# Dense products opened and closed at separate beats, redrawn tables of beats, and late loads as items of the tables

**Profile.** How to read it: one execution, slowest core, us unless ns; L and a number is a source line. 1 busy time by engine, 2 the same in 40 slices (tenths; PEclk the granted TensorE clock), 3 DMA queues, 4 the chain that set the end, 5 groups by cost and what they waited for, 6 DMA issues and landing times.

```text
span 1156.4 us, 20170 instructions
## 1 busy us (share of the span) xinstructions
PE 1046.7 (91%) x7104; PEld 635.0 (55%) x7104; DVE 774.6 (67%) x1898; ACT 606.8 (52%) x1154; POOL 452.5 (39%) x818
## 2 busy tenths in 40 slices
PE   5677979899999999999999999999999988898867
PEld 2243545546466646675466646675566545564535
DVE  3466757577786778767876778767866786565223
ACT  2134545455755467545754576546754574356422
POOL 5213352545543354435443544435542433225120
PEclk9778989899999999999999999999999999999989
DMA  5994456336513732446333542365142411500000
GB/s 170 117 129 64 118 96 96 61 55 93 84 40 50 108 56 48 78 70 84 66 66 51 80 76 46 66 92 77 47 80 52 48 55 38 66 11 2 13 6 18
DMA packets 58007, 77.28 MB, mean 67 GB/s; under 512 B 11813, under 2 KB 32373, under 8 KB 57846
## 3 DMA queue, kind: packets, MB, share of 16 engines
q1 hardware_dynamic: 57908, 76.00, 39.7%
HBM read 17.45 MB, written 4.19 MB: 19 GB/s over the span
## 4 chain that ended last, share of the span: by engine, by line
PE 62%; ACT 9%; DMA 8%; DVE 8%; SPq 6%; issue 5%; POOL 2%; DVEq 0%; ACTq 0%; POOLq 0%
PE dense L553 16%; PE dense L559 15%; PE pv_out L633 10%; PE scores L619 8%; SPq L518 5%; PE max_scores L599 5%; DMA q_stack<-parts_q 4%; PE max_scores L602 3%; DVE row_max L837 3%; PE dense L547 3%; DMA k_stack<-parts_k 2%; ACT probs L726 2%; DMA q_stack<-max_rows 2%; ACT inner L752 1%; PE dense L656 1%
## 5 line engine op out<-in xcount | busy, mean ns | idle before, releaser
L726 ACT ACTIVATE probs<-scores 128x512 f32<-128x512 f32 (+3 forms) x768 | 382.1, 531 | 288.8 <-PE scores L619 284.2
L837 DVE TENSOR_REDUCE row_max<-max_scores 128x1 f32<-128x512 f32 (+6 forms) x1024 | 446.8, 482 | 126.1 <-PE max_scores L602 124.7
L1005 POOL TENSOR_SCALAR_AFFINE_SELECT probs<-probs 128x256 f32<-128x256 f32 x512 | 219.7, 450 | 411.4 <-ACT probs L726 409.4
L619 PE MATMUL scores<-q_stack,k_stack 101*128 101x512 bf16 (+6 forms) x1024 | 270.3, 306 | 33.2 <-ACT probs L726 18.6
L599 PE MATMUL max_scores<-k_stack,q_stack 99*128 99x384 bf16 (+5 forms) x768 | 215.6, 281 | 19.0 <-DVE row_max L837 11.0
L602 PE MATMUL max_scores<-k_stack,q_stack 127*128 127x128 bf16 (+2 forms) x1024 | 186.2, 223 | 0.0
L633 PE MATMUL pv_out<-probs,v_ones 128*32 128x512 f32 (+6 forms) x2048 | 169.7, 449 | 0.0
L619 PEld LDWEIGHTS scores<-q_stack,k_stack 101*128 101x128 bf16 x1024 | 89.7, 98 | 79.6 <-ACT probs L726 37.9
L599 PEld LDWEIGHTS max_scores<-k_stack,q_stack 99*128 99x128 bf16 x768 | 76.1, 99 | 95.7 <-issue 47.2
L602 PEld LDWEIGHTS max_scores<-k_stack,q_stack 127*128 127x128 bf16 x1024 | 92.7, 100 | 64.8 <-issue 35.5
L559 PE MATMUL dense<-mlp_w,inner 128*128 128x256 f32 x512 | 122.8, 388 | 5.6 <-DVE inner L916 3.5
(11 more groups left out here) (86 smaller groups left out, 1193.1 us busy)
## 6 DMA issues: line engine op xcount, KB each, us to landing
q_stack<-parts_q SPq DMA_DIRECT2D x192, 128.0 KB
k_stack<-parts_k SPq DMA_DIRECT2D x192, 128.0 KB, 4.8
x_in<-in_x SPq DMA_DIRECT2D x8, 512.0 KB, 4.1
x_in<-in_ctx SPq DMA_DIRECT2D x8, 512.0 KB, 8.2
hidden<-in_x SPq DMA_DIRECT2D x8, 512.0 KB, 4.9
out_y<-hidden SPq DMA_DIRECT2D x32, 128.0 KB, 1.7
k_stack<-inner SPq DMA_DIRECT2D x6, 208.0 KB
q_stack<-max_rows SPq DMA_DIRECT2D x64, 8.0 KB
```

The lines of the kernel that those rows point to most:

```text
L619: last = pe.matmul(scores[:, part % EXP_BANKS, c0:c0 + w], keys[0:KALL, head, kb * P:(kb + 1) * P], queries[0:KALL, head, q0:T], start=Tru ...
L726: nc.scalar.activation(probs[:, head % (2 * GH), c0:c0 + w], scores[:, part % EXP_BANKS, 0:w], ACT.Exp, scale=SCALE).then_inc(exp_done, 1)
L837: last = nc.vector.tensor_reduce(row_max[:, g % 2, c:c + 1], max_scores[:, part % MAX_BANKS, c0:c0 + W[q]], AX.X, ALU.max)
L1005: nc.gpsimd.affine_select(out=v, in_=v, compare_op=ALU.is_ge, fill=0.0, base=q0 - kb * P + LAST[at.kind], pattern=[[0, 2], [1, P]], channe ...
```

**Starting point.**

- time before, median of 3 runs: 1155.69 us (1155.56 to 1156.69)
- time of the profiled execution: 1158.16 us
- its span: 1156.4 us
- TensorE (matmul) busy: 1046.7 us, 91%
- VectorE busy: 774.6 us, 67%
- ScalarE busy: 606.8 us, 52%
- GpSimd busy: 452.5 us, 39%
- mean granted clock of TensorE: 0.965

**Computes.**

```python
residual = hidden_states
x = layer_norm(hidden_states, ln1_g, ln1_b)
qkv = x @ c_attn_w + c_attn_b
q, k, v = jnp.split(qkv, 3, axis=-1)
a = _attn_core(split_heads(q), split_heads(k), split_heads(v), causal_bool=True)
hidden_states = merge_heads(a) @ attn_proj_w + attn_proj_b + residual
residual = hidden_states
x = layer_norm(hidden_states, lnx_g, lnx_b)
q = x @ q_attn_w + q_attn_b
kv = encoder_hidden_states @ x_kv_w + x_kv_b
k, v = jnp.split(kv, 2, axis=-1)
a = _attn_core(split_heads(q), split_heads(k), split_heads(v), extra_bias=scorer_logits, tril_diag2_additive=True)
hidden_states = residual + merge_heads(a) @ x_proj_w + x_proj_b
residual = hidden_states
x = layer_norm(hidden_states, ln2_g, ln2_b)
h = jax.nn.gelu(x @ fc_w + fc_b, approximate=True)
hidden_states = residual + (h @ mlp_proj_w + mlp_proj_b)
```

**Modification.** A new kind of item, `o` and a product's name, opens the product: TensorE claims the bank and makes the first half of it (the first chunk of features of a product by feature, or the first of two token tiles of a product by token). The item with the plain name then makes the second half and tells the reader. The two stand at different beats, so that other work can run between them. All tables, for the inner slots and those of both ends, are drawn up anew. Three sets of loads that were tied to other items become items of the tables: `dC`, the constant rows of the second stack, before tied to the self-attention keys of the second sequence; `dF` and `dP`, the weights of the MLP and of the cross projection, before tied to maxima of the second self-attention.

```diff
--- before.py
+++ after.py
@@ -94,39 +94,46 @@
 
 
 PLAN = {
-    "X": """1:ma.3 2:L1 3:m.3 5:v2.0 7:dk2.1< 10:v2.1 11:ta2.0 12:ta2.1 12:dq2.1< 14:t1.0 14:p2.0 15:t1.1 18:p2.1
-            20:q1.0 23:k1.0 25:q1.1 25:dq1.0 26:t2.0 28:t2.1 30:k1.1 30:f.0 31:R2 35:f.1 36:f.2 36:u.0 38:u.1 38:f.3
-            39:dk1.0 40:G.0 40:u.2 41:y.0 41:u.3 41:f.4 42:f.5 42:R3 44:u.4 44:u.5 46:G.1 46:G.2 47:y.1 47:f.6""",
-    "Y": """2:y.2 2:dR 2:R1 4:dk1.1 4:u.6 5:f.7 5:v1.0 9:u.7 9:G.3 11:v1.1 12:tc.0 14:y.3 14:ta1.0 14:ta1.1 17:tc.1
-            18:p1.0 18:p1.1 19:k2.0 21:k2.1 24:ma.0 24:dq1.1 24:m.0 25:tx.0 26:tx.1 28:dk2.0 30:q2.0 33:q2.1 36:ma.1
-            41:m.1 44:ma.2 45:m.2 46:dq2.0""",
+    "X": """0:ma.3 1:m.3 3:L1 3:ov2.0 6:v2.0 8:dq2.1< 8:dk2.1< 10:v2.1 11:ta2.0 12:ta2.1 13:t1.0 14:p2.0 15:t1.1
+            17:p2.1 19:oq1.0 20:q1.0 23:k1.0 25:q1.1 26:t2.0 28:t2.1 29:k1.1 30:f.0 31:R2 31:dq1.0 35:f.1 36:f.2
+            36:u.0 36:u.1 36:u.2 37:of.3 38:G.0 38:f.3 39:y.0 39:u.3 39:of.4 39:dk1.0 40:f.4 40:R3 41:f.5 42:u.4
+            44:u.5 45:G.1 46:y.1 46:G.2 46:f.6""",
+    "Y": """0:dR 2:u.6 3:y.2 4:R1 5:dk1.1 6:f.7 6:v1.0 8:u.7 10:v1.1 10:G.3 12:ta1.0 13:tc.0 15:tc.1 15:ta1.1 17:y.3
+            17:dq1.1 18:p1.0 18:p1.1 19:k2.0 21:k2.1 24:ma.0 24:m.0 25:tx.0 26:tx.1 30:oq2.0 30:q2.0 30:dk2.0
+            33:q2.1 36:ma.1 40:dq2.0 41:m.1 43:ma.2 45:m.2""",
 }
 UNUSUAL = {
-    ("Y", -1): """0:dq1.1 0:dk1.1 8:v1.0 8:v1.1 9:L1> 10:t1.0> 11:t1.1> 38:q1.0> 39:q1.1> 41:k1.0> 42:k1.1> 45:dq1.0>
-            46:dk1.0>""",
-    ("X", 0): """0:dR 2:v1.0 3:v1.1 5:tc.0 6:tc.1 7:dq1.1 7:dk1.1 18:k2.0 20:k2.1 22:R1 31:dk2.0""",
+    ("Y", -1): """0:dq1.1 5:dk1.1 6:dC> 9:ov1.0 10:v1.0 14:v1.1 16:L1> 19:t1.0> 23:t1.1> 31:oq1.0> 32:q1.0> 34:ok1.0>
+            41:k1.0> 41:q1.1> 43:ok1.1> 44:dq1.0> 47:k1.1> 47:dk1.0>""",
+    ("X", 0): """0:ov1.0 0:v1.0 0:dR 0:ov1.1 0:v1.1 8:tc.0 9:dk1.1 14:tc.1 17:dq1.1 22:R1 22:k2.0 23:ok2.1 27:k2.1
+            31:dk2.0""",
     ("Y", 0): """""",
-    ("X", 1): """0:dk2.1< 1:L1 8:v2.0 9:v2.1 10:t1.0 11:t1.1 12:ta1.0< 13:ta1.1< 14:p1.0< 15:p1.1< 18:tx.0< 19:tx.1<
-            20:R2 21:q2.0< 22:q2.1< 23:dq2.0< 23:dq2.1< 25:k1.0 27:k1.1 31:dk1.0 34:q1.0 36:q1.1 43:dq1.0""",
-    ("X", NB - 1): """2:ma.3 4:m.3 7:dq2.1< 7:dk2.1< 8:v2.0 9:v2.1 12:ta2.0 13:ta2.1 15:p2.0 17:p2.1 18:R2 20:tc.0 21:tc.1
-            23:k2.0 25:k2.1 26:t2.0 27:t2.1 31:dk2.0 31:f.0 33:u.0 33:f.1 35:u.1 35:f.2 36:G.0 38:y.0 38:u.2 38:f.3
-            39:R3 41:u.3 41:f.4 42:G.1 43:u.4 43:f.5 44:y.1 46:u.5 46:f.6 46:G.2""",
-    ("Y", NB - 1): """0:u.6 0:y.2 0:f.7 0:dR 2:u.7 3:G.3 4:R1 5:y.3 8:dk2.1 8:v2.0> 9:v2.1> 12:ta1.0 13:ta1.1 14:p1.0 15:p1.1
-            18:tx.0 19:tx.1 21:q2.0 22:q2.1 23:dq2.0 23:dq2.1 26:ma.0 28:m.0 35:ma.1 37:m.1 38:ma.2 40:m.2""",
-    ("X", NB): """0:ma.3 0:m.3""",
-    ("Y", NB): """12:ta2.0 13:ta2.1 15:p2.0 17:p2.1 18:R2 24:t2.0 25:t2.1 28:f.0 30:u.0 30:f.1 32:u.1 32:f.2 33:G.0 35:y.0
-            35:u.2 35:f.3 36:R3 38:u.3 38:f.4 39:G.1 40:u.4 40:f.5 41:y.1 43:u.5 43:f.6 43:G.2 45:u.6 45:y.2 45:f.7""",
-    ("X", NB + 1): """0:u.7< 0:G.3< 1:y.3< 3:ma.0< 3:m.0< 5:ma.1< 5:m.1< 8:ma.2< 8:m.2< 9:ma.3 9:m.3 12:ta2.0 12:ta2.1 12:p2.0
-            12:p2.1 12:t2.0 12:t2.1 12:f.0 12:f.1 12:u.0 12:u.1 12:f.2 12:G.0 12:R3 12:u.2 12:f.3 12:y.0 12:u.3
-            12:G.1 12:f.4 12:u.4 12:y.1 12:f.5 12:u.5 12:G.2 12:f.6 12:y.2 12:u.6 12:f.7 12:u.7""",
-    ("Y", NB + 1): """0:G.3 0:y.3 0:ma.0 0:m.0 0:ma.1 0:m.1 0:ma.2 0:m.2 0:ma.3 2:m.3""",
+    ("X", 1): """0:dk2.1< 3:ov2.0 3:L1 5:v2.0 5:dF< 10:v2.1 10:ta1.0< 11:ta1.1< 11:p1.0< 12:p1.1< 12:dP< 13:t1.0 16:t1.1
+            16:R2 17:tx.0< 17:tx.1< 19:q2.0< 19:q2.1< 20:dq2.0< 20:k1.0 22:dq2.1< 26:k1.1 32:q1.0 32:dk1.0 33:q1.1
+            35:dq1.0""",
+    ("X", NB - 1): """0:ma.3 2:m.3 5:ov2.0 6:v2.0 8:dq2.1< 9:dk2.1< 10:v2.1 12:ta2.0 13:ta2.1 15:p2.0 15:p2.1 16:tc.0 20:tc.1
+            23:t2.0 23:R2 25:ok2.0 27:k2.0 27:t2.1 29:k2.1 29:f.0 29:R3 30:f.1 32:u.0 32:f.2 32:dk2.0 32:u.1 35:G.0
+            35:y.0 36:u.2 36:f.3 38:f.4 41:u.3 42:G.1 43:u.4 43:y.1 43:of.5 44:f.5 44:u.5 46:G.2 46:f.6""",
+    ("Y", NB - 1): """0:of.7 0:dR 0:u.6 2:f.7 2:u.7 3:G.3 3:y.2 5:ov2.0> 6:v2.0> 6:y.3 7:dk2.1 9:v2.1> 9:R1 10:ta1.0 10:ta1.1
+            12:p1.0 13:p1.1 19:tx.0 19:tx.1 19:q2.0 20:q2.1 20:dq2.0 21:dq2.1 23:ma.0 24:m.0 32:ma.1 33:m.1 42:ma.2
+            42:m.2""",
+    ("X", NB): """31:ma.3 46:m.3""",
+    ("Y", NB): """13:ta2.0 14:ta2.1 16:op2.0 17:p2.0 17:p2.1 17:R2 24:t2.0 24:t2.1 26:f.0 28:u.0 29:f.1 30:f.2 30:u.1
+            33:G.0 33:u.2 34:of.3 35:R3 37:f.3 37:of.4 38:u.3 39:f.4 41:y.0 42:G.1 42:f.5 42:u.4 42:u.5 42:f.6
+            42:G.2 43:of.7 44:u.6 45:y.1 45:y.2 45:f.7""",
+    ("X", NB + 1): """0:u.7< 0:G.3< 1:y.3< 2:ma.0< 4:m.0< 5:ma.1< 5:m.1< 6:ma.2< 9:m.2< 10:ma.3 10:m.3 17:ta2.0 17:ta2.1
+            17:p2.0 17:p2.1 17:t2.0 17:t2.1 17:f.0 17:f.1 17:u.0 17:u.1 17:f.2 17:G.0 17:u.2 17:f.3 17:y.0 17:u.3
+            17:G.1 17:f.4 17:f.5 17:u.4 17:u.5 17:G.2 17:f.6 17:y.1 17:f.7 18:u.6 19:R3 19:u.7 20:y.2""",
+    ("Y", NB + 1): """0:ma.0 0:G.3 0:y.3 0:m.0 0:ma.1 0:m.1 5:ma.2 5:m.2 10:ma.3 22:m.3""",
 }
 
 EMPTY = (("Y", 0), ("X", NB))
 OFFSET = {"L1": 1, "t1": 1, "q1": 1, "k1": 1, "v1": 1, "dq1": 1, "dk1": 1,
-          "tc": 0, "k2": 0, "ta1": 0, "dR": 0, "R1": 0, "p1": 0, "tx": 0, "q2": 0,
+          "dC": 0, "dF": 0, "dP": 0, "tc": 0, "k2": 0, "ta1": 0, "dR": 0, "R1": 0, "p1": 0, "tx": 0, "q2": 0,
           "v2": -1, "R2": -1, "R3": -2, "dq2": 0, "dk2": 0,
           "ta2": -2, "p2": -2, "t2": -2, "f": -2, "u": -2, "G": -2, "y": -2, "ma": -2, "m": -2}
+HALVES = ("q1", "k1", "q2", "k2", "v1", "v2", "p1", "p2", "f")
+OFFSET.update({"o" + name: OFFSET[name] for name in HALVES})
 FIRST, END = -1, NB + 2
 
 
@@ -209,7 +216,8 @@
 
 def is_dense(name):
 
-    return name not in ("M", "S", "PV", "R1", "R2", "R3", "L1", "u", "G", "y", "ma", "dR", "dq1", "dk1", "dq2", "dk2")
+    return name[0] != "o" and name not in ("M", "S", "PV", "R1", "R2", "R3", "L1", "u", "G", "y", "ma", "dR",
+                                           "dq1", "dk1", "dq2", "dk2", "dC", "dF", "dP")
 
 
 
@@ -517,16 +525,16 @@
                                 if which == p_:
                                     sp.dma_start(dst[r * HD:(r + 1) * HD, :, :],
                                                  src[part * P // 2:(part + 1) * P // 2, p_].rearrange("p c t -> p (c t)")).then_inc(stack_loaded[name][part], 16)
-                        if n == 1 and name == "k1" and part == 1:
-                            constant_rows(1)
+                    if name == "dC":
+                        constant_rows(1)
+                    if name == "dF":
+                        load(late_loaded, (fc_w, w_fc))
+                    if name == "dP":
+                        load(late_loaded, (proj2_w, w_proj2), (mlp_w, w_mlp))
                     if name == "MT":
                         sp.wait_ge(max_rows_ready, at.n * NG + g + 1)
                         sp.dma_start(q_stack[at.n % 2][g // 2][KMAX:KALL, g % 2 * GH:(g % 2 + 1) * GH, :],
                                      max_rows[:]).then_inc(max_loaded, 16)
-                        if at.n == 1 and g == 1:
-                            load(late_loaded, (fc_w, w_fc))
-                        if at.n == 1 and g == 2:
-                            load(late_loaded, (proj2_w, w_proj2), (mlp_w, w_mlp))
                     if name == "m":
                         sp.wait_ge(out_ready, b * TB + part + 1)
                         sp.dma_start(out[b, part * P:(part + 1) * P, :], hidden2[:, part, :]).then_inc(out_stored, 16)
@@ -547,9 +555,9 @@
                     last = pe.transpose(dst[:, t * P:(t + 1) * P], src[:, t, part * P:(part + 1) * P], ident[:])
                 return last
 
-            def by_feature(dst, w, at, src):
-
-                for c in range(HC):
+            def by_feature(dst, w, at, src, some):
+
+                for c in some:
                     last = pe.matmul(dst, w[:, c, at:at + P], src[:, c, :], start=(c == 0), stop=(c == HC - 1))
                 return last
 
@@ -563,6 +571,8 @@
             def body(like, i):
                 k = 0
                 recent = [x_ for x_ in items(like - 1, i - 1) if is_dense(x_[0])] if like > FIRST else []
+
+                opened = []
 
                 def claim():
 
@@ -641,12 +651,24 @@
                         bank = claim()
                         pe.wait_ge(gelu_ready, b * PAIRS + PAIRS // 2)
                         by_token(dense[:, bank, 0:H], inner, mlp_w, 0, part, range(FC // 2), FC)
-                    if not is_dense(name):
+                    if name[0] == "o":
+                        opened.append((name[1:], part, b))
+                        claim()
+                    elif not is_dense(name):
                         continue
-                    bank = (BEFORE[like] + k) % 2 if name == "m" else claim()
-                    recent.append(item)
-                    k += 1
```

(27 more changed lines are left out.)

**After the run.** Run time went down by 3.1%.

The changed kernel takes 1120.32 us (median of four runs, 1119.72 to 1121.89) beside 1156.19 us of the kernel before: a ratio of 0.9692, interval 0.9675 to 0.9709, or 35.9 us less. The profiled execution took 1120.36 us, with a span of 1118.6 us.

A forecast was written before the change was run, and what follows sets the result against it. The prediction took TensorE to bound the kernel wherever its pipeline is full. Its terms, middle -2.5, head -4.5 and later maxima +1.5, with 0 for late weights and last tables, gave -5.5 us: 1150.2 us, range 1142.5 to 1158.0 us.

The forecast's parts named there:

- the ends: Head and tail of the kernel: the larger part of the gain must come from there, 4.5 us less idle, 1.5 us back.
- The middle: Stretch where TensorE's pipeline is full: part of about 9 us idle, and of similar short waits, can be won, 2.5 us.
- The tail: Tables of the last images: they keep nearly the same order, so 0 us was put down.
- The head: Start of the kernel, around 80 to 100 us: 4.5 us less idle time from earlier constant rows, 1.5 us back for later maxima.
- the constant rows leaving a saturated stretch: Head, 80 to 100 us: 960 KB of second-stack constants go before the second image's norm, 4.5 us less idle time.
- maxima landing later: Head: row maxima land later behind the early constants, 1.5 us lost; scores already wait 12.5 us for them.
- a granted clock of 0.67 in one stretch: Head, 80 to 100 us: TensorE busy only 15.10 of 20 us at this clock, DMA engines 0.86 busy; no term of its own.

**Why the forecast was far too small: the ends were worth 36 us, not 3.**

**The middle was right.** I had argued that TensorE bounds the middle at a full clock, that opening a product early adds no matmul and removes none, and that at most a part of some 9 us of idle time could be won there, 2.5 us. Between the same two instructions, nine attentions apart, the kernel took 567.68 us before and 565.88 us after: 1.8 us. With the halves taken out and all else kept it took 566.36 us.

**The tail was the step that failed most.** I had read the tables of the last slots as the same order again and put down 0. They gave 20.2 us by the two traces, and with the old tables put back in these slots alone the kernel took 1141.33 us, 21.0 us more than the changed one. The same items at shifted beats are not the same schedule: in one of these slots the projection of the self-attention and the norm behind it had three beats between them, now six. The wait of TensorE for the normed tile was 3.12 us before, and five microseconds at a granted clock of 0.59 followed. With this chain alone moved back the kernel took 1125.35 us, 5.0 us more (4.3 us in that slot of its trace), and showed the wait of 3.11 us and the fallen clock (0.70 and 0.62) again. The profile before already had the sign: the stretch of that slot took 77.07 us with 12.2 us of it idle on TensorE, where a cross-attention slot of the middle takes 60.5 us (from 815.79 to 876.33 us). I did not divide the tail by slots before I called it unchanged.

**The head was the right place, with the wrong size and the wrong mechanism.** I had booked 4.5 us for the constant rows leaving a saturated stretch, less 1.5 us for maxima landing later: 3 us. The head gave 15.8 us in the traces; with its old tables back the kernel took 1133.98 us, 13.7 us more. The constant rows alone, put back, cost 6.4 us (1126.74 us), and not in the way that the forecast had it.

I had read that the constants hold back the landing of the keys beside them. That landing was indeed what the kernel before waited for (10.0 to 12.8 us for six loads, and TensorE idle for 4.56 us behind it), but the constants were not what made it long: with them put back right behind the keys, the keys still landed in 5.2 to 7.2 us, beside 3.7 to 5.2 us in the changed kernel. The changed tables also took six loads of queries and the next input out of the queue ahead of the keys, and this I had not seen; no run has it alone.

What the constants cost in the run that puts them back is the small load of row maxima. The scores for the exponentials of four heads wait for 8 KB of maxima, and SyncE issues all loads of the kernel one behind the other, some 0.4 to 1.6 us each. The constants were issued from 80.10 to 89.84 us there, the maxima were ready at 88.8 us and issued only at 95.95 us, they landed 8.30 us later, and TensorE waited 11.06 us in one piece. In the kernel before no maxima stood behind the constants, so these 6.4 us are what the early place is worth in the new order, and not a part of the old loss. Maxima that land later because of the early constants I had booked at 1.5 us lost: up to the third group of maxima it is 4.4 us, and at the fourth the kernel is 7.1 us ahead of the one with the constants put back.

A small load behind large ones does explain a loss of the kernel before later in the head: six loads of queries and their small row of starting values at beat 43 instead of 35, ahead of such a load, cost 7.3 us (1127.62 us), 5.8 us of them in the stretch with the wait. There the 8 KB were issued at once and landed 7.54 us later, 7.36 us in the kernel before. These two moves put back one by one come to 13.7 us, as much as all three head tables; whether they add up was not tried.

The Trainium skill, "DMA: Bandwidth & Descriptors", section "Queues, rings and completion order", has that a DMA engine takes the descriptors of a ring in their order. The traces agree in the main, with the 8 KB landing 7.36 and 8.30 us after their issue behind such loads and 1.86 us at an emptier moment (59.46 us in the kernel before); but in the changed kernel the same load took 6.18 us from 62.70 us on, with the DMA engines 0.20 busy on average from 62 to 65 us, and why it did is open.

**The clock was missing from the sum.** I had named a granted clock of 0.67 in one stretch and given it no price. From 81 us at 1.2 GHz the kernel came down to 45 us. TensorE's busy time fell by 13.7 us with the same matmuls, which is over a third of the gain in span; 24.1 us are idle time. No run holds the clock and removes only the waits, so this division is read from the traces and not shown by an experiment; that waits come first and the lower clock after them is what the run with the chain moved back shows.

**The halves are a part, not the cause.** Without them the kernel took 1127.58 us, 7.3 us more than with them, a fifth of the whole gain. What can be located of this lies in the tail (ScalarE is busy for 26.67 of 40 us from 1040 to 1080 us of the kernel before): a whole product of 1.9 us stood between two tiles of scores there, ScalarE waited for it and read it before it took the next tile of scores, and TensorE then waited up to 1.47 us for a bank of scores. These waits on the exponentials fell from 4.4 to 1.4 us in the last 90 to 98 us, and are 3.3 us without the halves.

The main cause of the 35.9 us is therefore the placement in the tables of the first and last slots, 13.7 and 21.0 us when each was put back alone. Of the tail's gain (21.0 us by the medians, 19.0 us within the tail by the trace) the moved chain accounts for 4.3 to 5.0 us and the halves for some 4.7 us (2.7 us in the same slot and 2.0 us behind it, by the traces); the other 10 to 11 us lie with items that were not tried one by one. In single traces the head differs by 2.3 us and the end by 1.3 us between kernels that share them, so that terms of that size from one trace are not safe.

**What to carry to other kernels.**

Where the middle of a pipeline is full, divide both ends by slots, at instructions that every version has, and price each slot against a full one with the same work: its excess is an estimate of the most that another placement can win. Here the slot with the norm had 16.5 us above a full one and gave 9.6 us. A small load that a critical engine waits for must not stand in the issue queue behind large ones that nobody needs yet; look both at when it is issued and at the bytes that are still on their way then. A dependent chain with a long latency (project, norm, turn) wants its beats where other work can fill them; a wait of 3 us on TensorE brought a lower clock behind it in each kernel here that had it.

**What was not expected of the hardware.**

Ten DMAs of 960 KB together, moved to another place in the issue order, changed nothing in the bytes and 6.4 us in the time. Their issue alone held SyncE for 9.7 us, 0.7 to 1.6 us each, about as long as the bytes need at the 113 to 116 GB/s of that stretch (8.3 to 8.5 us, an estimate); the maxima behind them were issued 7.2 us after they were ready. With the chain of the norm moved back, one wait of 3.1 us, in 5 us in which TensorE was busy for 1.89 us, was followed by 6.8 us at the lower clock (0.80 granted on average from 953 to 970 us of that kernel).
